# Two attention stages: maxima subtracted on VectorE, high halves shared, and a fourth probability buffer

**Profile.** The page is one execution under the profiler, slowest core; times in us unless marked ns, Lnnn a source line. Parts: engine busy times, 40 slices in busy tenths (PEclk is TensorE's granted clock), DMA queues, the critical chain, the costliest instruction groups (busy, mean ns, idle before and its releaser), DMA issues.

```text
span 1372.8 us, 35023 instructions
## 1 busy us (share of the span) xinstructions
PE 1084.0 (79%) x13248; PEld 846.5 (62%) x13248; DVE 899.7 (66%) x2020; ACT 880.7 (64%) x2199; POOL 718.2 (52%) x798
## 2 busy tenths in 40 slices
PE   5787879988988888888889976656676676766898
PEld 3566657766766666666678854434554555555777
DVE  6589978888777887777665465544554465554453
ACT  3456756565565655555465587767887788778664
POOL 3656766777756655555322246554555555434220
PEclk9799999999999999999999987666676665566899
DMA  7556775665664464444421148667776767565300
GB/s 235 138 101 124 153 119 100 115 121 100 114 100 93 96 125 82 81 78 79 84 69 40 39 101 144 138 131 125 140 141 118 141 150 131 113 110 108 78 32 32
DMA packets 445687, 148.32 MB, mean 108 GB/s; under 512 B 408848, under 2 KB 442960, under 8 KB 445520
## 3 DMA queue, kind: packets, MB, share of 16 engines
q1 hardware_dynamic: 445520, 146.08, 54.9%
HBM read 32.77 MB, written 12.58 MB: 33 GB/s over the span
## 4 chain that ended last, share of the span: by engine, by line
PE 46%; DVE 17%; ACT 15%; issue 8%; POOL 8%; DMA 5%; SPq 1%; ACTq 0%; POOLq 0%; DVEq 0%
PE ps_j L1342 18%; PE ps_j L1547 13%; ACT prob L1046 7%; POOL phl L895 6%; PE ps_s L1479 6%; DVE rawmax L1280 5%; PE ps_s L1496 5%; DMA probT<-phl 3%; PE ps_o L1519 3%; DVE t L1211 2%; ACT phl L1055 2%; ACT t L1084 2%; DVE t L1210 2%; DVE xhat L1170 1%; DVE oT L1308 1%
## 5 line engine op out<-in xcount | busy, mean ns | idle before, releaser
L895 POOL TENSOR_TENSOR phl<-prob,phl 128x512 f16<-128x512 f32 (+1 forms) x384 | 437.2, 1161 | 324.9 <-ACT phl L1055 324.4
L1046 ACT ACTIVATE prob<-ps_s,negmax 128x256 f32<-128x256 f32 (+1 forms) x1024 | 340.6, 430 | 178.3 <-DVE negmax L1286 156.4
L1280 DVE TENSOR_REDUCE rawmax<-ps_s 128x2 f32<-128x512 f32 (+1 forms) x384 | 246.7, 671 | 139.5 <-PE ps_s L1496 106.2
L1342 PE MATMUL ps_j<-hT,wsplit 128*128 128x256 f16 x2208 | 295.4, 291 | 29.3 <-ACT t L1084 8.5
L1342 PEld LDWEIGHTS ps_j<-hT,wsplit 128*128 128x128 f16 x2208 | 220.0, 104 | 88.2 <-ACT t L1084 12.8
L1519 PE MATMUL ps_o<-vaug,probT 128*128 128x65 f16 (+3 forms) x4608 | 171.1, 185 | 77.5 <-DMA probT<-phl 63.0
L1055 ACT ACTIVATE phl<-prob 128x512 f16<-128x512 f32 (+1 forms) x384 | 226.2, 653 | 1.5
L1519 PEld LDWEIGHTS ps_o<-vaug,probT 128*128 128x128 f16 (+1 forms) x4608 | 158.9, 100 | 99.5 <-DMA probT<-phl 66.2
L1547 PE MATMUL ps_j<-wsplit,oT 128*128 128x256 f16 x1344 | 172.0, 290 | 22.3 <-DVE oT L1308 19.1
L1547 PEld LDWEIGHTS ps_j<-wsplit,oT 128*128 128x128 f16 x1344 | 135.7, 103 | 52.7 <-DVE oT L1308 17.5
L859 POOL TENSOR_TENSOR yt<-xt,rowsb 128x512 f32<-128x512 f32 x48 | 66.4, 1384 | 138.3 <-DMA x_after_ca<-yt 54.6
(11 more groups left out here) (110 smaller groups left out, 1410.7 us busy)
## 6 DMA issues: line engine op xcount, KB each, us to landing
probT<-phl SPq DMA_TRANSPOSE x384, 3.3
x_after_sa<-yt SPq DMA_DIRECT2D x16, 256.0 KB, 2.3
xt<-x_after_sa SPq DMA_DIRECT2D x16, 256.0 KB, 2.9
x_after_ca<-yt SPq DMA_DIRECT2D x16, 256.0 KB, 2.4
xt<-x_after_ca SPq DMA_DIRECT2D x16, 256.0 KB, 2.7
xt<-in_x SPq DMA_DIRECT2D x8, 256.0 KB, 2.9
wload<-in_L_xcond_sa_wkv SPq DMA_DIRECT2D x4, 512.0 KB, 4.2
x_after_ff<-yt SPq DMA_DIRECT2D x8, 256.0 KB, 2.1
```

The lines of the kernel that those rows point to most:

```text
L895: g.tensor_tensor(view(phl[s % NPH][:, LO, :]), prob[s % NE][:, 0:st.UN * st.NK].rearrange("p (u n) -> p u n", u=st.UN), view(phl[s % NPH] ...
L1046: last = a.activation(prob[s % NE][:, c], ps_s[i % 4][:, c], ACT.Exp, bias=negmax[s // 2 % 2][:, s % 2, u:u + 1])
L1280: v.tensor_reduce(raw[:, s % 2, 0:st.UN], ps_s[i % 4][:, 0:st.UN * st.NK].rearrange("p (u n) -> p u n", u=st.UN), AX_X, ALU.max, negate=Tr ...
L1342: last = te.matmul(ps_out, lhsT(a_, k, r), rhs(b_, k, r), start=(n == 0), stop=(n == len(todo) - 1))
```

**Timings so far.**

- median of 3 runs: 1379.62 us (1376.67 to 1381.85)
- profiled execution: its own time / its span: 1374.56 us / 1372.8 us
- TensorE matmul busy, share of the span: 1084.0 us, 79%
- VectorE busy: 899.7 us, 66%
- ScalarE busy: 880.7 us, 64%
- GpSimd busy: 718.2 us, 52%
- low halves on GpSimd, 384 of them: 437.2 us, mean 1161 ns
- exponentials on ScalarE, 1024 of them: 340.6 us, mean 430 ns
- high halves on ScalarE, 384 of them: 226.2 us, mean 653 ns

**Reference program.**

```python
def _attend(q, k, v):
    sim = jnp.einsum('bhid,bhjd->bhij', q, k) * HD ** (-0.5)
    attn = jax.nn.softmax(sim, axis=-1)
    out = jnp.einsum('bhij,bhjd->bhid', attn, v)
    return out.transpose(0, 2, 1, 3).reshape(out.shape[0], -1, D)

h1 = _modulate(_ln(x), sh_msa, sc_msa)
q, k, v = jnp.split(h1 @ W_qkv + b_qkv, 3, axis=-1)
x = x + (_attend(_heads(q), _heads(k), _heads(v)) @ W_proj + b_proj)
h2 = _modulate(_ln(x), sh_x, sc_x)
ctx = text_embed @ W_ctx + b_ctx
q = _heads(h2 @ W_q); k = _heads(ctx @ W_k); v = _heads(ctx @ W_v)
x = x + (_attend(q, k, v) @ W_out + b_out)
h3 = _modulate(_ln(x), sh_mlp, sc_mlp)
x = x + (gelu(h3 @ W_fc1 + b_fc1) @ W_fc2 + b_fc2)
```

**Modification.** In the second cross attention VectorE subtracts the maxima from the scores into `prob` (`D`), and ScalarE takes one exponential over the 480 columns in place. In the second self attention every second high half is a copy on VectorE (`HV`). There are four float32 `prob` buffers instead of three in all stages. To make room, `v32` now lies in `t2[1]`, a buffer of the first layer. Several estimated lengths of the planner are changed, so its order can change everywhere.

```diff
+NE, NPH, NPT = 4, 4, 8
+        self.diff = self.small and cross
+    def high(self, i):
+        return ("DVE", "HV") if self.vbias and i % 2 else ("ACT", "HA")
...
-                         *[("ACT", "E") + self.sets[s] for s in range(max(0, s0 - 4), s0)])
+                         *[("DVE" if self.sets[s][0].st.diff else "ACT", "D" if self.sets[s][0].st.diff else "E")
+                           + self.sets[s] for s in range(max(0, s0 - 4), s0)])
...
-                    if s % 2:
+                    if st.diff:
+                        self.add("DVE", "D", t, i, n + j - 3, ("DVE", "M", t, i),
+                                 ("POOL", "H") + self.sets[s - NE])
+                    elif s % 2:
                         self.add("DVE", "N", t, i, n + j - 3, ("DVE", "M", t, i))
...
-        v32 = sb("v32", [P, TT, D])
-        NE, NPH, NPT = 3, 4, 8
+        v32 = t2[1][:, :].rearrange("p (t d) -> p t d", t=TT)
...
-                pool.wait_ge(p_hi, s + 1)
+                if st.high(i)[0] == "DVE":
+                    pool.wait_ge(p_hi_v, nth("HV", t, i) + 1)
+                else:
+                    pool.wait_ge(p_hi, nth("HA", t, i) + 1)
...
+                    if st.diff:
+                        act.wait_ge(d_ready, nth("D", t, i) + 1)
+                        p = prob[s % NE][:, 0:st.UN * st.NK]
+                        a.activation(p, p, ACT.Exp, bias=lnscale[:, 0:1]).then_inc(e_ready, 1)
+                    else:
                         act.wait_ge(max_ready, s // 2 + 1)
...
+                elif what == "D":
+                    s = set_of(t, i)
+                    dve.wait_ge(max_raw, s + 1)
+                    dve.wait_ge(p_lo, s - NE + 1)
+                    view = lambda x: x[:, 0:st.UN * st.NK].rearrange("p (u n) -> p u n", u=st.UN)
+                    v.tensor_tensor(view(prob[s % NE]), view(ps_s[i % 4]),
+                                    rawmax[s // 2 % 2][:, s % 2, 0:st.UN].unsqueeze(2).to_broadcast([P, st.UN, st.NK]),
+                                    ALU.add).then_inc(d_ready, 1)
+                elif what == "HV":
+                    s = set_of(t, i)
+                    dve.wait_ge(e_ready, s + 1)
+                    if s >= NPH:
+                        dve.wait_ge(pt_in[(s - NPH) % NPT], 16 * ((s - NPH) // NPT + 1))
+                    v.tensor_copy(phl[s % NPH][:, HI, :], prob[s % NE][:, :]).then_inc(p_hi_v, 1)
...
                     n = nth("S", t, i)
-                    if n:
+                    if n and plan.quads[n - 1][0].st.diff:
+                        pe.wait_ge(d_ready, nth("D", plan.quads[n - 1][0], 4 * plan.quads[n - 1][1] + 3) + 1)
+                    elif n:
                         pe.wait_ge(e_ready, 4 * n)
```

More of the change, by code:

```diff
@@ L142, in length @@
                        if att else 0, "AV": (0.5 if cross else 0.95) if rope else 1.5},
-        "DVE": lambda: {"W": 1.4, "LN": 1.3, "LX": 1.1, "CN": 0.6, "CX": 0.5, "LNT_out": 0.7, "CT_out": 0.6,
+        "DVE": lambda: {"W": 1.4, "LN": 1.3, "LX": 1.4, "CN": 0.6, "CX": 0.5, "LNT_out": 0.75, "CT_out": 0.75,
                         "CP_out": 0.45, "Q_out": 1.4, "K_out": 1.4, "V_raw": 0.85,
-                        "V_out": 1.5 if att and st.vbias else 0.7 if rope else 0.45, "M": 0.68, "N": 0.2,
-                        "NO": 0.7 if rope else 0.8, "OT_out": 0.42, "F1_out": 0.75, "WO_out": 0.7,
+                        "V_out": 0.84 if att and st.vbias else 0.7 if rope else 0.45, "M": 0.68, "N": 0.27,
+                        "D": 0.68, "HV": 0.55,
+                        "NO": 0.68 if rope else 0.76, "OT_out": 0.42, "F1_out": 0.75, "WO_out": 0.7,
                         "MOD_out": 0.5, "COEF": 0.9},
@@ L149, in length @@
                         "K_out": 1.7 if cross else 2.4, "V_out": 0.85 if att and st.vbias else 0.6 if rope else 0.45,
-                        "E": 1.4 if cross else 0.85, "H": 0.63, "OT_out": 0.4, "F1_out": 1.6},
-        "POOL": lambda: {"LN": 1.0, "CN": 0.75, "XB": 1.3, "Q_out": 1.46, "K_out": 1.46, "H": 1.16},
+                        "E": (0.62 if st.diff else 1.52) if cross else 0.96, "HA": 0.66, "OT_out": 0.4, "F1_out": 1.6},
+        "POOL": lambda: {"LN": 1.15, "CN": 0.8, "XB": 1.38, "Q_out": 1.46, "K_out": 1.46, "H": 1.16},
     }[eng]()[what]
@@ L320, in place @@
                 if st.vbias:
-                    self.add("DVE", "V_raw", t, i, o + n + 0.5, ("PE", "V", t, i), t.b and out("V", 0, prev))
+                    self.add("DVE", "V_raw", t, i, o + n + 0.5, ("PE", "V", t, i),
+                             *([out("V", 0, prev)] if t.b else [("POOL", "Q_out", T[2 * NB - 1], 3),
+                                                                ("POOL", "K_out", T[2 * NB - 1], 1)]))
                 self.add("ACT", "V_out", t, i, o + n + 0.5, ("DVE", "V_raw", t, i) if st.vbias else ("PE", "V", t, i),
@@ L338, in place @@
                     s, i = s0 + j, 4 * q + j
[L339 to L343, removed]
+                    self.add("ACT", "E", t, i, n + j - 3, ("DVE", "D", t, i) if st.diff else ("DVE", "N", t, i | 1),
+                             ("POOL", "H") + self.sets[s - NE] if s >= NE else None)
+                    self.add(*st.high(i), t, i, n + j, ("ACT", "E", t, i),
+                             ("SP", "H") + self.sets[s - NPH] if s >= NPH else None)
+                    self.add("POOL", "H", t, i, n + j, st.high(i) + (t, i))
                     self.add("SP", "H", t, i, n + j - 9, ("POOL", "H", t, i),
-                             ("PE", "AV") + self.set_read[s - 8] if s >= 8 else None)
+                             ("PE", "AV") + self.set_read[s - NPT] if s >= NPT else None)
                 for i, (tile, units) in enumerate(st.products(q)):
@@ L480, in run @@
                     heads[user[0]].append(user)
-        self.order, self.ropes, self.ends, self.done = order, ropes, max(clock.values()), done
+        self.order, self.ropes, self.ends, self.done, self.issued = order, ropes, max(clock.values()), done, issued
     def count(self):
@@ L562, in build @@
         epsb = sb("epsb", [P, 2, TT])
+        lnscale = sb("lnscale", [P, 1])
         tick = sb("tick", [P, 1])
@@ L666, in build @@
         p_hi = sem("p_hi")
+        p_hi_v = sem("p_hi_v")
+        d_ready = sem("d_ready")
         p_lo = sem("p_lo")
@@ L823, in _ @@
             g.memset(headmask[:, :], 1.0).then_inc(ident_step, 1)
+            g.memset(lnscale[:, :], math.log(P_SCALE))
             g.memset(epsb[:, 0, :], stages[0].eps)
@@ L1040, in _ @@
                     s = set_of(t, i)
[L1041 to L1049, removed]
+                    if st.diff:
[3 more added lines that the diff above has]
+                    else:
+                        act.wait_ge(max_ready, s // 2 + 1)
+                        if s >= NE:
+                            act.wait_ge(p_lo, s - NE + 1)
+                        for u in range(st.UN):
+                            c = slice(u * st.NK, (u + 1) * st.NK)
+                            last = a.activation(prob[s % NE][:, c], ps_s[i % 4][:, c], ACT.Exp,
+                                                bias=negmax[s // 2 % 2][:, s % 2, u:u + 1])
+                        last.then_inc(e_ready, 1)
+                elif what == "HA":
                     s = set_of(t, i)
@@ L1255, in _ @@
                         dve.wait_ge(v_ready, nth("V_out", plan.t[t.G - 1], 0) + 1)
+                    else:
+                        dve.wait_ge(q_ready, nth("Q_out", plan.t[2 * NB - 1], 3) + 1)
+                        dve.wait_ge(k_ready, nth("K_out", plan.t[2 * NB - 1], 1) + 1)
                     for tt in range(TT):
```

**Forecast.** No engine is full in the second layer's attention stages; a loop of one quad, whose four score banks must be read before new scores, sets the pace. 1379.6 - 59 (32 self, 27 cross) gives 1321 us, range 1285 to 1355.

**After the run.** The edit saved 2.5% of the run time.

With the change the kernel takes 1342.77 us (median of 4 runs, 1340.13 to 1346.97) against 1378.14 us before (4 runs, 1375.16 to 1381.85): a ratio of 0.9745, 95% interval 0.9708 to 0.9782. That is 35.4 us less; 59 were forecast, and the time lies in the range of 1285 to 1355. The profiled execution took 1346.97 us, its span is 1345.2 us. It is the slowest of the four, and the profiled execution of before, 1374.56 us, was faster than each of its four, so the two spans show only 27.6 us of the gain.

The account below looks back on a forecast made before the run.

Parts of the forecast that it names:

- The loop of the self attention: Second layer's self attention: a fourth buffer lets all eight exponentials run together; 1.0 us for each of 32 quads, 32 us.
- the one on the high halves: Second self attention: every second high half moves to VectorE, so ScalarE loses 1.3 us a quad, within the 32 us.
- The way to a slower end: Second self attention: high halves waiting on VectorE delay next maxima 0.5 us in 32 quads; about 1396 us; slower 0.05.
- The cross attention: Second layer's cross attention: VectorE's subtraction frees the banks, a quad takes about 9 us; 1.7 us for 16 quads, 27 us.
- The rest of the kernel: Outside the two attention stages no gain was counted; the first layer, PE 88.92 us of 100 busy, should hardly move.
- DMA: Busy 0.75 in the self stage, it takes part of the gain back; both stage terms already allow for it.

**Why the prediction came out as it did.**

The change made the kernel 35.4 us faster, 1378.1 to 1342.8, where 59 had been forecast. The main cause is the fourth float32 probability buffer: put alone into the kernel before, it gives 31.2 us (1379.7 to 1348.6). Second is the subtraction on VectorE in the second cross attention: added to a kernel with four buffers it gives 26.4 us (1358.2 to 1331.8), and taken out of the whole change it costs 28.5 us. Against these stand the alternate high halves on VectorE, with the plan made for them: they cost 11.0 us (1331.8 to 1342.8) or, without the subtraction, 13.1 (1358.2 to 1371.3). The rest is the planner's new order of instructions: with the planner's new estimated lengths, three buffers and neither of the moves the kernel took 1399.1 us, 21 more than before; with four buffers the cost of these lengths, 1358.2 against 1348.6 us, is not clear of the noise. In the profiled executions the self attention lost 10.6 us where 32 were forecast and the cross attention 32.6 where 27 were forecast, while the rest of the kernel, for which no term was forecast, became 15.7 us longer.

**The loop of the self attention** was read rightly. A quad is four sets of scores, and all must be read from PSUM before the next quad's scores are written. The prediction said that with three buffers the fourth set's exponentials wait for the first set's low half, with up to 1.99 us a quad of high halves and waiting ahead of them, and counted 1.0 us a quad. In the trace of before three high halves stand there in 24 of 32 quads and one in the other eight; from the sixth exponential to the seventh it took 1.83 us on average, and with the fourth buffer alone 0.35. Adding the buffer shortened this stage by 28.7 us under the old lengths (301.2 to 272.5), 0.9 a quad, and by 32.5 under the new (309.6 to 277.1). That the size met is in part luck: the 1.0 was a guess at what is left of 1.99, and it was meant for the high halves' move too. The Trainium skill, "Perfetto Trace Analysis", section "Optimization Strategy", says that the same gap repeating on the engine that should be saturated can mean too few buffers for the next tile; the trace agrees, ScalarE's wait for GpSimd's low half fell from 10.5 us to 0.3 under the old lengths and from 11.1 us to none under the new.

**The step that failed is the one on the high halves.** The prediction wrote that ScalarE loses 1.3 us a quad when every second high half moves to VectorE, and counted it among what makes the self attention 32 us shorter. ScalarE did lose time: in the self attention it was busy 191.2 us with the whole change, and 221.2 with the same kernel's high halves all on ScalarE. But that time was not in the loop. With four buffers only 1.06 of a quad's four high halves stand among its eight exponentials, and 1.00 after the move; the others come behind the last one. So the move made the stretch of the eight exponentials 0.15 us shorter (3.86 to 3.71) and not 1.3. The whole change shortened the self attention by 10.6 us only; the copies on VectorE, with the plan made for them, gave back 10 to 16 us (280.2 to 290.6 with the subtraction, 277.1 to 293.2 without).

**The way to a slower end was near in size by luck, not in mechanism.** It said that a copy waiting in order on VectorE holds up the next quad's maxima, 16 us in all. The trace has these waits, 34.8 us in line 1328, and the cost of 11 to 13 us is near. But VectorE mostly spent them where it would have waited for scores: the first maxima followed the start of the scores after 1.96 us, against 1.91 with all high halves on ScalarE. (Without the subtraction it was 2.00 against 1.81, where the scores themselves took 0.12 us longer.) What grew is the time from the ready constant to the first exponential, from 0.12 to 0.48 us a quad, 11.5 us over the stage: there ScalarE waits for Q and K projections that the new order puts ahead of exponentials, 20.7 us in the stage against 4.4. With the plan of the changed kernel kept and the copies made by ScalarE, so that VectorE waits for none of them, this stretch took 0.59 us and the kernel 1353.1 us, not the 1331.8 of ScalarE's copies under a plan of their own; but there a second high half stood among the exponentials of a quad, which lengthened them by 0.63 us, so this run alone does not part the two causes. The trace points to the order that the planner makes for the copies; no run changed that order alone with the copies on VectorE, and which places in it cost how much stays open.

**The cross attention** was forecast at 27 us less and came out at 32.6 (170.4 to 137.7 over 15 quads). The quad takes 9.2 us, 9 were estimated. That the subtraction now frees the banks shows in the trace: the last quad's scores wait 0.32 us for it, where before they waited 5.93 us for the exponentials. But not all of the gain is the subtraction's: the fourth buffer takes the wait for the low half out of this loop too (5.9 us before, none with the buffer alone), and alone it shortened the stage by 6.7 us under the old lengths; the subtraction gave 20 to 26 (160.8 to 141.0; 163.5 to 137.7). One reading behind the forecast was off: the 11.5 us between two quads' scores ran from the middle of the first quad's scores, which had started at 1188.71 and not at 1189.71, so that quad took 12.5 us. The mean of the stage was 11.4, near the misread one.

**The rest of the kernel**, of which the prediction said that the first layer should hardly move, became 15.7 us longer in the profiled executions: the second layer's first scores came at 800.2 instead of 790.7 us, and the end after the last quad grew by 6.1 us. TensorE's granted clock in the first layer was lower, 0.86 against 0.92 from 400 to 500 us and 0.95 against 1.00 from 100 to 200. The prediction had no term for a new order outside the two stages. In every variant the first scores come later than before, at 796.2 to 802.7 us, with the old lengths and a fourth buffer too (800.7). Ahead of them stand the same 8140 or 8141 matmuls each time. With the new lengths and three buffers these were busy 668.1 us at a mean granted clock of 0.97 (before 668.9 at 0.96) and the first scores came 5.5 us later, so that much is not the clock. In the six profiles with four buffers they were busy 677.6 to 683.7 us at 0.94 or 0.95. So part of the late start goes with a lower clock; why it was lower, and whether it is so in every execution, is not shown.

**DMA**, forecast to take part of the gain back, did not visibly do so: its busy share was 0.71 before and 0.74 after in the self attention and rose from 0.63 to 0.80 in the cross attention, but TensorE's waits for the transposed halves fell, from 46.2 to 36.5 us and from 12.0 to 10.8. Single quads did lose to it: one of these waits in the cross attention lasted 5.45 us, where the longest before was 2.4.

**What to carry to other kernels.**

Where a loop hands a buffer round several engines, read which instruction waits for the buffer's release and what stands ahead of it on its own engine: one more buffer was worth 0.9 to 1.0 us a quad in the self attention here, where moving copies off ScalarE, the stage's busiest engine, cost time. Work that stood outside the loop that sets the pace gained nothing here by moving, however busy its engine was. And where a planner lays out fixed orders, each moved instruction and each changed estimate makes another program: here changed estimates cost 21 us with three buffers. So measure each part of such a change with the plan it gets, and also the plan alone.

**What the runs showed of the hardware.**

A small instruction of VectorE that reads and writes SBUF stretched while GpSimd was running: the constant added to four maxima in the second self attention. In the kernel before, 56 of its 64 executions met an idle GpSimd and took 0.17 us each; the mean was 173 ns. With the new lengths and four buffers 26 of 64 stood beside a GpSimd instruction and took 0.48 us on average and up to 1.11; the other 38 took 0.17 as before. Timeline of this second kernel, VectorE first:

```profile
999.74 0.90 DVE L1313 TENSOR_SCALAR negmax<-rawmax 128x4 f32<-128x4 f32 x1
...
1021.94 0.86 DVE L1313 TENSOR_SCALAR negmax<-rawmax 128x4 f32<-128x4 f32 x1
```

and GpSimd at these times:

```profile
999.46 1.15 POOL L914 TENSOR_TENSOR phl<-prob,phl 128x512 f16<-128x512 f32 x1 [3.65 <-ACT phl L1079]
...
1018.16 4.62 POOL L914 TENSOR_TENSOR phl<-prob,phl 128x512 f16<-128x512 f32 x4 [3.06 <-ACT phl L1079]
```

Both end within 0.03 us of the end of GpSimd's instruction (1000.61 and 1022.78), and so do all 19 that took over 0.25 us. The mean of this addition in that stage was 295 ns here and 310 in the whole change; the maxima, which read PSUM, stayed at 683 ns before and 682 in the whole change. The Trainium skill, "SBUF — State Buffer", section "Who interferes with whom", says that VectorE and GpSimd share a port pair under an exclusive lock, so that the later of the two blocks until the other ends, that a `tensor_scalar` can take it and a `tensor_reduce` on trn2 never does; these rows agree.
